# Row maxima spread by a broadcast weight, fewer column sums on TensorE in the last head pair, and key weights and context loaded first

## The edit

Four things. (1) The maxima `m4` become fp32r and are read as a stationary operand broadcast along its free axis, against an identity `eyer`, in four matmuls of 128 columns; `diag` and its four VectorE operations are gone. (2) `PE_QUADS` goes from five chunks to three. In the last pair, from its second chunk on, both units of scores are issued ahead of the attend, and the denominators of the pair before behind them. ScalarE waits for GpSimd's last sum ahead of the masks of self-attention. (3) The loads begin with w_k and the first context chunk, then x, w_v and w_q; the high and low parts of these are made first, the norm behind them; the first keys precede the transposes of the normalised x; the queries come behind the first chunk's values and ahead of its looks. The staged buffers get other addresses. (4) TensorE begins with ten 128x128 products of the identity whose result nobody reads. Tiles and semaphores that are only renamed (`onesr`, `dg_ready`) are left out here.

```diff
@@ -66,7 +66,7 @@
 NU = 2 * NCH
-PE_QUADS = (1, 3, 5, 7, 8)
+PE_QUADS = (2, 5, 8)
 SUMMED = [p * NU + j for p in range(PAIRS) for j in range(NU) if p + 1 < PAIRS or j // 2 not in PE_QUADS]
@@ -208,9 +207,11 @@
+        stage[0] += 2 * CHUNK * 4
+        wraw = staged("wraw", [P, 4, 512])
         wq = staged("wq", [P, CC, XH * XD])
+        stage[0] = ks_at + N_CTX * 4 + 7 * CHUNK * 4
         xn0 = staged("xn0", [P, TT, C])
-        wraw = staged("wraw", [P, 4, 512])
@@ -445,9 +448,6 @@
         def _(sp):
-            sp.dma_start(xs[:, :, :], x.rearrange("(t p) c -> p t c", p=P)).then_inc(x_in, 16)
-            sp.dma_start(wq[:, :, :], w_q.rearrange("(a p) n -> p a n", p=P)).then_inc(qw_in, 16)
             def context_in(i):
@@ -463,7 +463,9 @@
             context_in(0)
+            sp.dma_start(xs[:, :, :], x.rearrange("(t p) c -> p t c", p=P)).then_inc(x_in, 16)
             key_value_weights(1, w_v, vw_in)
+            sp.dma_start(wq[:, :, :], w_q.rearrange("(a p) n -> p a n", p=P)).then_inc(qw_in, 16)
             context_in(1)
@@ -584,11 +586,6 @@
-            act.wait_ge(const_ready, CONST)
-            ln_root(0)
-            xt_copy(0, 0, xnT0)
-            xt_copy(0, 1, xnT0)
             def weights_hi(i):
@@ -612,10 +609,6 @@
-            weights_hi(0)
-            context_hi(0)
-            weights_hi(1)
             def values_out(half, g):
@@ -642,10 +635,15 @@
+            weights_hi(0)
+            context_hi(0)
+            act.wait_ge(const_ready, CONST)
+            ln_root(0)
+            weights_hi(1)
+            keys_hi(0, 0)
+            xt_copy(0, 0, xnT0)
+            xt_copy(0, 1, xnT0)
             for c in range(NCH):
-                if c == 0:
-                    queries_hi(0)
-                    keys_hi(0, c)
                 if c + 1 < NCH:
@@ -654,6 +652,8 @@
                 values_out(0, 2 * c + 1)
+                if c == 0:
+                    queries_hi(0)
@@ -727,6 +727,7 @@
             act.wait_ge(pv_done, PAIRS * JT)
+            act.wait_ge(summed, len(SUMMED))
             for m, src in ((mask4[:, :, :], mask[:, P:2 * P].rearrange("p (a k) -> p a k", a=1).broadcast_to([P, 4, P])),
@@ -839,8 +840,6 @@
                 dve.memset(gsel[32 * r:32 * r + 1, :], 1.0).then_inc(gsel_ready, 1)
-            dve.wait_ge(x_in, 16)
-            layernorm(0, xs, xn0)
             def weights_lo(i):
@@ -863,6 +862,8 @@
             context_lo(0)
+            dve.wait_ge(x_in, 16)
+            layernorm(0, xs, xn0)
             weights_lo(1)
@@ -873,18 +874,14 @@
             def look_max(p, c, k):
+                if p and c == NCH - 1:
+                    dve.wait_ge(top_ready, p)
                 dve.wait_ge(pr_done, looked(p, c, k) + 1)
                 dve.wait_ge(pr_max, 4 * NCH * (p + 1))
-                link(dve.tensor_reduce(m4[:, p % 2, :], mx[:, :, :], AX_X, ALU.max))
-                if p:
-                    dve.wait_ge(mb_done, p)
-                for i in range(4):
-                    k = 2 * (i % 2) + i // 2
-                    dve.tensor_scalar(diag[:, i * P:(i + 1) * P], ident[:, :], m4[:, p % 2, k:k + 1], None,
-                                      ALU.mult).then_inc(dg_ready, 1)
+                dve.tensor_reduce(m4[:, p % 2, :], mx[:, :, :], AX_X, ALU.max).then_inc(top_ready, 1)
@@ -1160,17 +1157,16 @@
-            pe.wait_ge(const_ready, CONST)
-            transposed(0, xn0)
-            pe.wait_ge(qw_in, 16)
-            pe.wait_ge(xt_ready, CC)
-            for p in range(PAIRS):
-                for ct in range(CC):
-                    ins = mm(QP[p // 2][:, (p % 2) * T:(p % 2 + 1) * T], wq[:, ct, p * P:(p + 1) * P], xnT0[:, ct, :],
-                             start=(ct == 0), stop=(ct == CC - 1))
-                if p % 2:
-                    ins.then_inc(qp_done, 1)
+            def queries():
+                pe.wait_ge(qw_in, 16)
+                pe.wait_ge(xt_ready, CC)
+                for p in range(PAIRS):
+                    for ct in range(CC):
+                        ins = mm(QP[p // 2][:, (p % 2) * T:(p % 2 + 1) * T], wq[:, ct, p * P:(p + 1) * P], xnT0[:, ct, :],
+                                 start=(ct == 0), stop=(ct == CC - 1))
+                    if p % 2:
+                        ins.then_inc(qp_done, 1)
@@ -1227,8 +1223,11 @@
                 ps = bank_free("spread", p)
-                pe.wait_ge(dg_ready, 4 * (p + 1))
-                mm(ps[:, :], onesr[:, :], diag[:, :], start=True, stop=True).then_inc(mb_done, 1)
+                pe.wait_ge(top_ready, p + 1)
+                for i in range(4):
+                    k = 2 * (i % 2) + i // 2
+                    ins = mm(ps[:, i * P:(i + 1) * P], m4[:, p % 2, k:k + 1].broadcast_to([P, P]), eyer[:, :], start=True, stop=True)
+                ins.then_inc(mb_done, 1)
@@ -1255,6 +1254,9 @@
+            pe.wait_ge(const_ready, CONST)
+            for i in range(10):
+                mm(PV[:, 0:P], ident[:, :], ident[:, :], start=True, stop=True)
             pe.wait_ge(wlo, 2)
@@ -1266,10 +1268,12 @@
                 if c == 0:
+                    transposed(0, xn0)
                     pe.wait_ge(wlo, 4)
                 if c == 0:
+                    queries()
                     pe.wait_ge(qh_ready, 1)
@@ -1328,7 +1332,7 @@
                         ins = mm(DEN[32 * g:32 * g + 32, :], ones[0:r, 0:32], ering[(p * NU + t // 2) % RING][0:r, :, t % 2, :],
-                                 start=(c == PE_QUADS[0]), stop=(t + 4 >= JT))
+                                 start=(c == PE_QUADS[0]), stop=(t == max(i for q in PE_QUADS for i in tiles_of(q) if i % 4 == g)))
                     ins.then_inc(quad_done, 1)
@@ -1358,13 +1362,17 @@
                         spread_max(p)
-                    if p and g == 2:
+                    if ahead and p and g == 2:
                         spread_den(p - 1)
-                    if u:
+                    if u and (ahead or g == 0):
                         attend_chunk(*before(p, g))
                     scores(u + 1)
+                    if g == 2 and not ahead:
+                        spread_den(p - 1)
+                    if g and not ahead:
+                        attend_chunk(*before(p, g))
             attend_chunk(PAIRS - 1, NCH - 1)
```

More of the change, by code:

```diff
@@ L165, in perceiver @@
         ones = at("ones", [P, P], F32)
-        onesr = at("onesr", [P, P], F32R)
+        eyer = at("eyer", [P, P], F32R)
         negr = at("negr", [P, P], F32R)
@@ L180, in perceiver @@
         esum = [at("esum", [P, 2, 2, T], F32), esum_odd]
-        diag = at("diag", [P, 512], F32R)
         ot_at = base + top[0]
@@ L186, in perceiver @@
         mx = at("mx", [P, 4, NCH], F32)
-        m4 = at("m4", [P, 2, 4], F32)
+        m4 = at("m4", [P, 2, 4], F32R)
         st = at("st", [P, TT, 6], F32)
@@ L314, in perceiver @@
         pr_done, pr_max = sem("pr_done"), sem("pr_max")
-        dg_ready, mb_done, mb_ready = sem("dg_ready"), sem("mb_done"), sem("mb_ready")
+        top_ready, mb_done, mb_ready = sem("top_ready"), sem("mb_done"), sem("mb_ready")
         st_done, mid_ready, e_ready, pv_done = sem("st_done"), sem("mid_ready"), sem("e_ready"), sem("pv_done")
@@ L393, in perceiver @@
                 takes_scores(p * NU + 2 * g + 1)
+                if not ahead and g == 2:
+                    takes(("den", p - 1), den_kept, p)
         quads_free = last_use[6]
@@ L897, in up_projections @@
                         dve.tensor_copy(dst[:, :, :, k], src[:, :, :, 1 - k]).then_inc(bd_ready, 1)
-                dve.tensor_copy(onesr[:, :], ones[:, :]).then_inc(gsel_ready, 1)
+                dve.tensor_copy(eyer[:, :], ident[:, :]).then_inc(gsel_ready, 1)
                 dve.tensor_scalar(negr[:, :], ones[:, :], -1.0 / XD, None, ALU.mult).then_inc(gsel_ready, 1)
@@ L1151, in keep_busy @@
                 for i in range(n):
-                    mm(o[:, 0:P], onesr[:, :], negr[:, :], start=True, stop=True)
+                    mm(o[:, 0:P], eyer[:, :], negr[:, :], start=True, stop=True)
             def transposed(n, xn):
```

## The computation

```python
x = x + xattn(layernorm(x), ctx_768, prompt, w_prompt, w_img, w_q, w_k, w_v, w_out, b_out)

def xattn(x, context, prompt, w_prompt, w_img, w_q, w_k, w_v, w_out, b_out):
    q = x @ w_q
    ctx = concatenate([context, prompt @ w_prompt, x @ w_img], axis=1)   # 4096 + 64 + 256 keys
    k, v = ctx @ w_k, ctx @ w_v
    attn = softmax(einsum('bhid,bhjd->bhij', qh, kh) * 64 ** -0.5)
    out = einsum('bhij,bhjd->bhid', attn, vh)
    return out @ w_out + b_out
```

## Baseline

| | before |
|---|---|
| median of 3 runs | 461.23 us (459.44 to 462.95) |
| the profiled execution's own time, its span | 459.42 us, 457.6 us |
| TensorE matmul busy | 431.8 us (94%) |
| VectorE busy | 340.0 us (74%) |
| ScalarE busy | 251.5 us (55%) |
| GpSimd busy | 163.0 us (36%) |
| chain of waits that ended last | TensorE 86%, ScalarE 5%, VectorE 5%, GpSimd 3%, DMA 1% |
| mean granted TensorE clock | 0.985 of full |

### One profiled run, no edit

How to read it: one execution, slowest core, us unless ns; L and a number is a source line. 1 busy time by engine, 2 the same in 40 slices (tenths; PEclk the granted TensorE clock), 3 DMA queues, 4 the chain that set the end, 5 groups by cost and what they waited for, 6 DMA issues and landing times.

```text
span 457.6 us, 9067 instructions
## 1 busy us (share of the span) xinstructions
PE 431.8 (94%) x3552; PEld 348.2 (76%) x3552; DVE 340.0 (74%) x635; ACT 251.5 (55%) x511; POOL 163.0 (36%) x101
## 2 busy tenths in 40 slices
PE   3999989999799999999996889899999999999997
PEld 2787766666477878776663556388999999999997
DVE  4588648888667678868996466355867889998883
ACT  4575374444254545444443464527957795776651
POOL 2455006888265565447885455410000000000000
PEclk9999999999699999999998999999999999999999
DMA  8990000000000000010000000499000554660000
GB/s 230 250 286 3 0 1 1 1 1 1 2 1 0 1 2 1 0 47 2 1 1 0 1 1 1 147 308 363 5 1 1 196 196 147 222 217 5 1 1 24
DMA packets 18922, 30.64 MB, mean 67 GB/s; under 512 B 2432, under 2 KB 14208, under 8 KB 18880
## 3 DMA queue, kind: packets, MB, share of 16 engines
q1 hardware_dynamic: 18752, 29.79, 21.0%
q0 software_dynamic: 128, 0.26, 0.2%
HBM read 29.79 MB, written 0.26 MB: 66 GB/s over the span
## 4 chain that ended last, share of the span: by engine, by line
PE 86%; ACT 5%; DVE 5%; POOL 3%; issue 1%; DMA 1%; DVEq 0%; POOLq 0%; ACTq 0%
PE bank L1317 13%; PE bank L1214 10%; PE bank L1302 10%; PE bank L1203 8%; PE bank L1513 5%; PE bank L1518 5%; PE bank L1514 5%; PE bank L1224 4%; PE bank L1536 3%; PE bank L1535 3%; ACT ering L683 3%; PE bank L1538 2%; PE bank L1421 2%; POOL esum L555 2%; PE bank L1390 2%; DVE ering L929 1%
## 5 line engine op out<-in xcount | busy, mean ns | idle before, releaser
L929 DVE TENSOR_TENSOR ering<-bank,mb 128x512 f32<-128x512 f32 (+1 forms) x128 | 79.3, 666 | 33.4 <-PE bank L1302 31.2
L877 DVE TENSOR_REDUCE mx<-bank 128x1 f32<-128x512 f32 (+1 forms) x144 | 87.6, 659 | 21.5 <-PE bank L1224 21.3
L683 ACT ACTIVATE ering<-ering 128x512 f32<-128x512 f32 (+1 forms) x128 | 74.4, 614 | 35.3 <-DVE ering L929 35.2
L555 POOL TENSOR_TENSOR esum<-esum,ering 128x1024 f32<-128x1024 f32 (+1 forms) x32 | 74.4, 2324 | 15.3 <-ACT ering L683 12.8
L1317 PE MATMUL bank<-ering,v 128*64 128x256 f32 (+1 forms) x560 | 73.0, 398 | 4.7 <-ACT ering L683 2.8
L1302 PE MATMUL bank<-qh,ks 64*128 64x256 f32 (+1 forms) x560 | 65.6, 293 | 0.7 <-DVE ering L929 0.7
L555 POOL TENSOR_TENSOR esum_odd<-esum_odd,ering 128x1024 f32<-128x1024 f32 (+1 forms) x22 | 51.4, 2338 | 38.0 <-ACT ering L683 37.7
L635 ACT ACTIVATE ks<-bank 128x512 fp32r<-128x512 f32 (+1 forms) x36 | 20.9, 580 | 76.4 <-PE bank L1214 76.4
L1317 PEld LDWEIGHTS bank<-ering,v 128*64 128x64 f32 (+1 forms) x560 | 37.4, 139 | 31.9 <-ACT ering L683 10.5
L1302 PEld LDWEIGHTS bank<-qh,ks 64*128 64x128 f32 (+1 forms) x560 | 48.9, 188 | 12.0 <-issue 9.9
L1513 PE MATMUL bank<-xh,gu_l 128*128 128x256 f32 x180 | 47.2, 284 | 0.0
(11 more groups left out here) (213 smaller groups left out, 956.2 us busy)
## 6 DMA issues: line engine op xcount, KB each, us to landing
wgu<-exp_wgu SPq DMA_DIRECT2D x8, 1408.0 KB, 6.3
wd<-exp_wd SPq DMA_DIRECT2D x8, 640.0 KB, 7.5
wdt_s<-wdT SPq DMA_DIRECT2D x3, 1024.0 KB, 11.5
raw<-ctxT SPq DMA_DIRECT2D x3, 512.0 KB, 9.1
wgu<-base_wgu SPq DMA_DIRECT2D x1, 1408.0 KB, 6.2
raw<-ctxT SPq DMA_DIRECT2D x5, 256.0 KB, 8.4
wd<-exp_wd SPq DMA_DIRECT2D x16, 64.0 KB, 7.4
wd<-base_wd SPq DMA_DIRECT2D x1, 640.0 KB, 7.5
```

What stands on the lines that cost most here:

```text
L555: pool.tensor_tensor(acc_e, acc_e, ering[n % RING][0:r, :, part, :], ALU.add).then_inc(summed, 1)
L683: act.activation(e, e, ACT.Exp, scale=XD ** -0.5).then_inc(e_ready, 1)
L877: dve.tensor_reduce(mx[:, k, c:c + 1], bank_at["look", p, c, k][:, 0:keys_of(c)], AX_X, ALU.max).then_inc(pr_max, 1)
L929: dve.tensor_tensor(ering[u % RING][0:r, h, 0:n, :], bank_at["scores", u, h][0:r, 0:n * T].rearrange("p (n t) -> p n t", n=n), top_of, ALU ...
```

## On the chip

New time over old: 0.9722, so faster.

The changed kernel takes 448.21 us (median of 4 runs, 447.74 to 448.30) against 460.68 us for the kernel before (median of 4, 459.44 to 462.95): a ratio of 0.9722, 95% interval 0.9682 to 0.9762, so 2.8% faster, 12.5 us. The profiled execution took 448.15 us, its span is 446.2 us (457.6 before).

The account below looks back on a forecast made before the run. TensorE was taken to bound the kernel wherever the change acts: 461.2 - 10 (boundaries) - 5 (last pair) + 3 (start) = 449 us, forecast as 450.5 us because gains overlap, 8 in 10 between 444.5 and 457.

Parts of the forecast that it names:

- Boundaries between head pairs: Ahead of the second and fourth pairs: TensorE's waits for VectorE's scaled identities shrink and the clock stays up, 10 us gained.
- half a low clock: Behind those waits: shorter idle keeps the clock up, about 4.5 us back at the second pair, 1 us at the fourth.
- Last pair: Last head pair: fewer column sums on TensorE and no wait for ScalarE inside each chunk, 5 us gained.
- the order of scores and products: Last pair: both score units ahead of the product with the values remove a 0.38 us wait, times eight, about 3 us.
- Column sums: Last pair: three chunks instead of five have column sums on TensorE, about 1.0 us each, 2 us less.
- Start: Kernel start: values start about when they did, queries now stand behind them, second chunk's keys 3 us later, a loss.
- The rival, a clock that falls at the new idle time between keys and values: Start: clock falls, 5 us more; with 5 us kept at the boundary and 5 lost at start, about 461; within 1%: 0.13.
- the 1.5 us that the forecast took off for their overlap: Whole kernel: gains overlap, so the sum of 449 us became a forecast of 450.5 us.

## Review

### Why the prediction was right, step by step

The forecast was 450.5 us (444.5 to 457); measured were 448.2 us. The main cause of the gain is that TensorE hardly stands idle any more between head pairs while VectorE scales four identities by the row maxima, and that its clock no longer falls at that idle time: with this part alone undone, the kernel took 456.4 us, 8.2 us more than the 448.2 of the whole change.

- **Boundaries between head pairs, forecast at 10 us, half of it waiting and half a low clock.** Right in mechanism, a little large: 8.2 us by undoing this part alone (6.3 to 9.7 by the single runs), 9.4 us by lining up the two traces. The waits of 2.65 and 3.58 us shrank to nothing and 0.98 us. The forecast of half for the clock held too: in the old kernel with these waits left in place, but TensorE fed with idle products during them, the granted clock around the second pair's boundary stayed at 1.00 instead of 0.66 and the time fell from 461.7 to 456.7 us. By the traces 4.9 us of the two boundaries are the waiting (forecast 4.5) and 4.7 us the clock, 3.1 us of it at the second pair (forecast 4.5) and 1.6 us at the fourth (forecast 1).
- **Last pair, forecast at 5 us, 3 of them by the order of scores and products.** Too small, 6.4 us in the times and 7.0 in the traces: 5.05 us from issuing both units of scores ahead of the product with the values (453.3 us with the old order alone put back), 1.4 us from making two chunks' column sums fewer on TensorE (449.6 us with those put back). The step that was mis-sized is the order: I took 0.38 us of waiting, eight times. It is 0.38 us of waiting and 0.22 us because sixteen products with the values run in one piece instead of two, in each of seven chunks, and TensorE's wait for ScalarE's copy of the third pair's result shrank from 1.79 to 1.06 us (with the old order it is 1.79 again): 2.7 + 1.5 + 0.7 = 4.9 us, worked out from the traces.
- **Column sums, forecast at 2 us of that.** 2.05 us in the traces of the last pair, so the size held. The times show 1.4 us, since the run with five chunks' sums happened to have a start 0.95 us quicker. That GpSimd would find time for four more additions of 2.4 us held; its last ends within 0.4 us of TensorE's last product with the values, so there is little room to give it more.
- **Start, forecast as a loss of 3 us because the queries stand behind the values.** The size came out, 3.4 us (with the old start alone put back the kernel took 444.8 us), and the queries did move behind the values, but the agreement is partly luck. As forecast, the first keys start 3.8 us sooner, which gains little, since the high part of w_v was made at 11.86 us in both kernels: ScalarE now makes the norm's roots ahead of it. The value products started at 14.19 us instead of 14.64, and the queries, which used to run while w_v was awaited, follow with 4.3 us. Two things nearly cancelled out. A low clock in the new start, which the sum left out, cost about 2.6 us, as the next point works out. And the old start was slow as well: its queries, counted at 5.2 us, took 5.2, 6.2 and 6.6 us in three kernels that have it, against 3.6 us in kernels whose queries ran at full pace, and with them moved everything behind.
- **The rival, a clock that falls at the new idle time between keys and values, priced at 5 us.** The clock did fall, but sooner: the key products ahead of that idle time already took 0.63 us instead of 0.40, behind 2.7 us of idle time that follow the leading products. The granted clock was 0.50 from 14 to 20 us, and value products took 0.41 us instead of 0.28. That costs 1.9 us in the values (twenty products at 0.213 us apart instead of 0.12) and 0.7 us in the queries (4.3 us instead of 3.6), 2.6 us and not 5. What decides when the clock falls there stays open: with gaps of 2.7 to 3.0 us ahead of them, the key products ran at full pace in one kernel and slow in three others. The ten leading products did not prevent it, and no run took them away alone.

The four parts add up to 8.2 + 5.05 + 1.4 - 3.4 = 11.3 us of the 12.5. The remaining 1.2 us isn't assigned: the parts were not timed beside the whole, and the kernel before alone spread over 4 us, from 458.9 to 463.1. Lining up the traces of before and after splits all of it: 9.4 us at the boundaries and 7.0 in the last pair, less 4.7 at the start and 0.3 lost between these, are the 11.4 us of the span. So the gains simply added up, and the 1.5 us that the forecast took off for their overlap stood for nothing that the runs show.

As for the Trainium skill: "TensorE: Matmul & The Clock Gate", section "HAM oscillation — how this bites in real kernels", describes a kernel whose waits for loads are each followed by work at the lower clock, so that each wait is paid for twice. The trace agrees for waits on VectorE: 2.65 us of idle time were followed by some 9 us at half speed, and feeding this gap and the one of 3.58 us gave 5.0 us back.

### What to carry to other kernels

An idle stretch on the bounding engine has two prices, its own length and the clock behind it; here the two were about equal (4.9 and 4.7 us), and the second can be had alone by feeding TensorE into a bank that will be overwritten. Where a small per-partition result has to be spread over the free axis, TensorE can read it as a broadcast weight against a constant identity, which takes the elementwise engine's scaling off the path (its last maximum stays on it, with 0.98 us of waiting ahead of the fourth pair). Starting the first work sooner is worth little while the second piece of work waits for an operand that is ready no sooner: look for what fills the waiting time before moving it, and here the best median of the kernels that were run, 444.8 us, is that of the one without the new start.

### What the runs showed of the hardware

- **A small operation can triple beside a busy neighbour.** Four VectorE operations of 128x128 took 0.87 us when GpSimd was idle (ahead of the first pair), and 2.57 to 2.59 us when GpSimd was in the midst of its additions; the longest single one lasted 1.37 us, the median 0.28. In the kernel before, VectorE and GpSimd ahead of the fourth pair:

```profile
242.75 3.75 POOL L555 TENSOR_TENSOR esum<-esum,ering 128x1024 f32<-128x1024 f32 x2
...
244.22 2.57 DVE L886 TENSOR_SCALAR diag<-ident,m 128x128 fp32r<-128x128 f32 x4
```

  "SBUF — State Buffer" in the Trainium skill, section "SBUF: two separate sides", says that a VectorE operation in a two-port mode, or with two inputs in SBUF, and a GpSimd operation lock a shared port pair for a whole instruction, so that the loser waits. These rows fit that if the operations for diag ran in such a mode, which no row shows, and no run took GpSimd's additions away to prove it.
- **The granted clock is not the whole tale of a start.** In the changed kernel with scores and products with the values alternating in the last pair as before, the records show a clock of 1.00 from 14 to 18 us, but its value products take the same 0.41 us as those of the changed kernel, whose records show 0.50 there:

```profile
14.00:18.00 4.00, 3.56 (x16) 3.56 (x17) 0.98 (x2) 2.03 (x5) 2.55 (x2) 1.00 1.10 277
```

```profile
16.09 0.41 PE L1197 MATMUL bank<-wv1h,c1l 128*128 128x256 f32 x1
```

  The length of one kind of product is the surer measure: inside a run, a value product takes 0.28 us at full pace and 0.41 us slow in the starts read here.
- **The clock goes with the spread of the times, though that is not shown to be its cause.** Seven runs of the kernel before, all timed on one occasion, lie between 459.67 us, with a mean granted clock of 0.985, and 463.14 us, with 0.978. The four runs of the changed kernel lie within 0.6 us, and in the one that was profiled the clock stays up at the boundaries.
